# Merging a kernel's setup block into its attention block, and loading expert rows into eight buffers

**Trace summary.** How to read it: one execution, slowest core, us unless ns; L and a number is a source line. 1 busy time by engine, 2 the same in 40 slices (tenths; PEclk the granted TensorE clock), 3 DMA queues, 4 the chain that set the end, 5 groups by cost and what they waited for, 6 DMA issues and landing times. The chain is left out here.

```text
span 993.8 us, 22335 instructions
## 1 busy us (share of the span) xinstructions
PE 834.2 (84%) x8335; PEld 675.1 (68%) x8335; DVE 755.4 (76%) x2033; ACT 574.5 (58%) x1777; POOL 417.2 (42%) x368
## 2 busy tenths in 40 slices
PE   3059999998999899989998999989999989379465
PEld 0047888777877777777877777777777868356354
DVE  2646867798889888889888998798889957365345
ACT  1236776775677567666765776477657661034422
POOL 1333334334734474347535633654365322124500
PEclk8589999999999999999999999999999999798889
DMA  9440102011310211030000000000000339973286
GB/s 311 129 144 1 65 2 94 13 57 34 117 60 7 73 36 65 3 94 11 2 12 19 8 13 1 20 7 2 1 21 7 109 101 258 215 229 93 79 315 238
DMA packets 50889, 76.17 MB, mean 77 GB/s; under 512 B 10627, under 2 KB 41627, under 8 KB 50784
## 3 DMA queue, kind: packets, MB, share of 16 engines
q1 hardware_dynamic: 34448, 61.30, 19.6%
q10 hardware_dynamic: 10528, 9.37, 3.2%
q0 software_dynamic: 5808, 4.09, 1.5%
HBM read 52.59 MB, written 34.66 MB: 88 GB/s over the span
## 5 line engine op out<-in xcount | busy, mean ns | idle before, releaser
L770 ACT ACTIVATE probs<-sc,neg_max 128x256 f32<-128x256 f32 x512 | 238.0, 499 | 32.4 <-DVE neg_max L904 32.4
L724 ACT ACTIVATE probs_t<-tb 128x512 f32<-128x512 f32 x256 | 139.8, 606 | 180.2 <-PE tb L1354 180.2
L642 POOL TENSOR_TENSOR rope_a<-rope_a,rope_b 128x512 f32<-128x512 f32 x80 | 103.5, 1294 | 284.6 <-DVE rope_b L892 283.8
L898 DVE TENSOR_REDUCE row_max<-sc 128x4 f32<-128x1024 f32 x128 | 155.2, 1213 | 28.9 <-PE sc L1342 28.6
L1354 PE MATMUL tb<-ident,probs 128*128 128x128 f32 x1024 | 138.0, 277 | 1.7 <-ACT probs_t L724 0.9
L1368 PE MATMUL tb<-probs_t,v 128*64 128x256 f32 x1024 | 124.7, 386 | 0.0
L1390 PE MATMUL op<-wo,heads_t 128*128 128x256 f32 x512 | 121.2, 380 | 0.8 <-DVE heads_t L927 0.8
L1354 PEld LDWEIGHTS tb<-ident,probs 128*128 128x128 f32 x1024 | 112.2, 141 | 13.0 <-issue 4.4
L770 ACT ACTIVATION_READ_ACCUMULATOR probs<-sc,neg_max 128x1 f32 x512 | 119.4, 233 | 0.0
L1342 PE MATMUL sc<-k_t,q_t 32*128 32x256 f32 x3072 | 109.8, 288 | 0.0
L201 POOL TENSOR_TENSOR q_t<-rope_a,q_t 128x512 fp32r<-128x512 f32 x64 | 82.1, 1283 | 57.9 <-ACT q_t L746 57.8
(11 more groups left out here) (202 smaller groups left out, 1515.8 us busy)
## 6 DMA issues: line engine op xcount, KB each, us to landing
expert_rows_out<-zero SPq DMA_DIRECT2D x8, 1536.0 KB, 6.6
w_gate_up<-in_w_gate_up SPq DMA_DIRECT2D x16, 768.0 KB, 10.8
gathered<-expert_rows_out SPq DMA_DIRECT2D x8, 1536.0 KB, 8.3
w_down<-in_w_down SPq DMA_DIRECT2D x16, 384.0 KB, 12.9
expert_rows_in<-zero SPq DMA_DIRECT2D x1, 3264.0 KB, 17.1
w_raw<-in_wqkv ACTq DMA_DIRECT2D x12, 256.0 KB, 11.7
mod_b<-modulation ACTq DMA_DIRECT2D x8, 384.0 KB
rows<-expert_rows_in SPq DMA_DIRECT2D x12, 192.0 KB, 5.9
```

The costliest lines, as they stand in the source:

```text
L642: nc.gpsimd.tensor_tensor(rope_a[:, job.par], rope_a[:, job.par], rope_b[:, job.par], ALU.add).then_inc(roped, 1)
L724: nc.scalar.activation(dst, tb[bank][:, :], ACT.Copy).then_inc(drained[bank], 1)
L770: nc.scalar.activation(probs[:, par, i, h], sc[:, h, i], ACT.Exp, bias=neg_max[:, par, h, i:i + 1], accum_out=row_sum[:, par, h, i:i + 1]) ...
L898: nc.vector.tensor_reduce(row_max[:, par, heads], sc[:, heads], AX.X, ALU.max).then_inc(row_max_done, 1)
```

**Starting point.**

| what | before |
|---|---|
| median of 3 runs | 1003.65 us |
| profiled execution, own time | 995.89 us |
| its span | 993.8 us |
| TensorE matmul busy | 834.2 us (84%) |
| VectorE busy | 755.4 us (76%) |
| ScalarE busy | 574.5 us (58%) |
| GpSimd busy | 417.2 us (42%) |
| TensorE busy in the first 50 us | 7.47 us |
| TensorE busy from 300 to 700 us | 369.30 of 400 us |
| gather of `expert_rows_out` begins | 939.98 us |

**Reference program.**

```python
mod = (silu(c) @ wmod).reshape(8, 6, 1, 256)      # c: 8 x 256, wmod: 256 x 1536
sa, ca, ga, sb, cb, gb = (mod[:, i] for i in range(6))
ga, gb = (sign(g) * maximum(abs(g), 0.25) for g in (ga, gb))
h = layernorm(x) * (1 + ca) + sa
q, k = rope(h @ Wq + bq) * s, rope(h @ Wk + bk) * s      # 32 query heads, 8 key heads of 64
v = h @ Wv + bv
probs = softmax([where(abs(i - j) <= 128, q @ k.T, -1e9), sink])
x = x + ga * (probs[..., :-1] @ v @ Wo + bo)
h = layernorm(x) * (1 + cb) + sb
ids, w = grouped_topk(sigmoid(h @ gate_w), bias)  # 6 of 64 experts, 4 of 8 groups
buf[expert, slot] = h[token]                      # at most CAP = 48 slots an expert
y = (silu(buf @ w_gate) * (buf @ w_up)) @ w_down  # 256 -> 96 -> 256, for each expert
x = x + gb * (sum_j w_j * y[slot_j] + shared_expert(h))
```

**Modification.** The block `setup` is gone; its work stands in `attention`, most of it in the `start` functions. The condition is loaded turned (128 channels x 16). The shift and scale of the first sequence are computed by a product whose left operand is the condition's column repeated 128 times, so that the result stands in all 128 partitions of `op` and needs no trip through DRAM. The rest of the modulation is computed channel by channel after the first four projections, turned, and stored in DRAM in another order. Statistics of the first two tiles are taken at the start and those of the others in steps 0 to 3, with the inverse root by three Newton steps on VectorE. Weight units 0 to 5 are split in the start and units 6 to 11 in steps 0 to 4; the low part is written over the raw weights. Tiles of the first norm lie now in front of the output weights, so more expert weights belong to the first group that is loaded. At the end ScalarE loads three buffers of rows; the other five and then the keys (`meta`) are loaded by SyncE in the block of the experts, and there are eight buffers of rows. At most 13 chunks of expert weights are held.

```diff
-            proj_end = nc.sbuf_base
+                w_raw=nc.alloc_sbuf_tensor_at("w_raw", [P, NU, KM, S], F32, offset=base + NU * KM * S * 4),
...
+                h_norm=sa("h_norm", [P, NT, M]), ht_hi=sa("ht_hi", [P, KM, S], F32R), ht_lo=sa("ht_lo", [P, KM, S], F32R),
+                rope_a=sa("rope_a", [P, 2, 2, S]), rope_b=sa("rope_b", [P, 2, 2, S]),
             )
+            proj_end = nc.sbuf_base
+            k.update(wo=sa("wo", [P, H * D // P, M]))
             w = expert_weights(nc, ctx, base, proj_end)
-            setup(nc, t, k, late, xbuf, mod_dram)
...
+        SPLIT_FIRST = 6
+        def splits(n):
+            return [u for u in range(SPLIT_FIRST, NU) if {6: 0, 7: 0}.get(u, u - 7) == n]
+        def load_unit(eng, u):
+            eng.dma_start(k["w_raw"][:, u], t["wqkv"][u].rearrange("(k p) w -> p k w", p=P)).then_inc(w_in[u], 16)
@@ SyncE, attention @@
             def end():
                 sp.wait_ge(proj_done, units[NG_ALL - 3, "first"].pj + 1)
+                sp.wait_ge(lo_done, units[NG_ALL - 3, "first"].rope + 1)
...
+            def start():
+                sp.dma_start(cond_t[:].rearrange("p k b -> p (k b)"), t["c"]).then_inc(small_in, 16)
+                sp.dma_start(w_mod[:, :, 0:2 * M], wmod[:, :, 0:2 * M]).then_inc(mod_in, 16)
+                sp.dma_start(x[:, 0:NT], rows_x[:, 0:NT]).then_inc(x_in, 16)
+                sp.dma_start(ident[:], t["ident"]).then_inc(ident_in, 16)
+                for dst, src in (... seven constants ...):
+                    sp.dma_start(dst, src).then_inc(const_in, 16)
+                for u in range(4, SPLIT_FIRST):
+                    load_unit(sp, u)
+                sp.dma_start(w_mod[:, :, 2 * M:], wmod[:, :, 2 * M:]).then_inc(mod_rest_in, 16)
+                for u in range(SPLIT_FIRST, NU):
+                    load_unit(sp, u)
+                sp.dma_start(x[:, NT:], rows_x[:, NT:]).then_inc(rest_in, 16)
+                for dst, src in (... six operands of router and shared expert ...):
+                    sp.dma_start(dst, src).then_inc(late["ffn_in"], 16)
+                sp.wait_ge(mod_done, 1)
+                sp.dma_start(k["wo"][:], t["wo"].rearrange("(d p) m -> p d m", p=P)).then_inc(late["wo_in"], 16)
+                sp.wait_ge(mod_step, MOD_STEPS + 1)
+                sp.dma_start(mod_dram.rearrange("a b (h c) -> (a b h) c", h=2), mod_t[:]).then_inc(mod_out, 16)
...
@@ GpSimd, attention @@
+            def weights_lo(u):
+                pool.wait_ge(w_hi_done, u + 1)
+                split(nc.gpsimd, k["w_hi"][:, u], k["w_lo"][:, u], k["w_raw"][:, u]).then_inc(w_lo_done, 1)
@@ (in step, last) @@
+                for u in splits(n):
+                    weights_lo(u)
             def start():
-                nc.gpsimd.memset(early["meta"][:], 0.0).then_inc(meta_cleared, 1)
-                norm_modulate(0)
+                nc.gpsimd.memset(k["zero"][:], 0.0).then_inc(zeroed, 1)
+                for u in range(4):
+                    weights_lo(u)
                 for name in ("K0", "Q0"):
                     rope_add(units["start", name])
                     rope_lo(units["start", name], 0)
                 rope_add(units["start", "Q1"])
+                for u in range(4, SPLIT_FIRST):
+                    weights_lo(u)
+                nc.gpsimd.memset(early["meta"][:], 0.0)
@@ ScalarE, attention @@
             def start():
+                for u in range(4):
+                    load_unit(act, u)
+                act.wait_ge(small_in, 16)
+                nc.scalar.activation(cond_e[:], cond_t[:], ACT.Exp, scale=-1.0).then_inc(cond_exp, 1)
+                weights_hi(0)
+                weights_hi(1)
+                act.wait_ge(stat_step, STAT_STEPS)
                 norm_scale(0)
+                weights_hi(2)
+                weights_hi(3)
                 ht_high(0)
                 rope_hi(units["start", "K0"], 0)
                 rope_hi(units["start", "Q0"], 0)
                 rope_hi(units["start", "Q1"], 1)
+                for u in range(4, SPLIT_FIRST):
+                    weights_hi(u)
             def end():
...
-                for a in range(ROWS):
+                for a in range(ROWS_FIRST):
                     load_rows(act, early, xbuf, a)
-                for q in range(2):
-                    act.dma_start(early["meta"][q * PAIR_ROWS:q * PAIR_ROWS + CAP],
-                                  xbuf.rearrange("(e two s) m -> two s e m", two=2, s=CAP)[q, :, :, M:]).then_inc(early["meta_in"], 16)
@@ VectorE, attention @@
+            def first_modulate():
+                dve.wait_ge(spread, 1)
+                dve.wait_ge(h_scaled, 2)
+                nc.vector.scalar_tensor_tensor(h_norm[:], op[:, 1:2].to_broadcast((P, NT, M)), 1.0, h_norm[:], ALU.add, ALU.mult)\
+                    .then_inc(h_mult, 1)
+                dve.wait_ge(h_mult, 1)
+                nc.vector.tensor_tensor(h_norm[:], h_norm[:], op[:, 0:1].to_broadcast((P, NT, M)), ALU.add).then_inc(h_ready, 2)
@@ (in step) @@
+                if n == 0:
+                    modulations_out()
+                    dve.wait_ge(rest_in, 16)
+                if n < 3:
+                    first_stats(range(NT, B * NT)[n * 5:n * 5 + 5])
+                if n == 3:
+                    first_scales(range(NT, B * NT))
             def start():
+                condition()
+                dve.wait_ge(x_in, 16)
+                first_stats(range(NT))
+                first_scales(range(NT))
...
+                first_modulate()
+                constants_ready()
                 ht_low(0)
                 for name in ("K0", "Q0", "Q1"):
                     for part in range(4):
                         rope_product(units["start", name], part)
+                modulations()
@@ TensorE, attention @@
             def project(nb, job):
                 pe.wait_ge(ht_ready, nb + 1)
+                if nb == 0:
+                    pe.wait_ge(w_lo_done, job.u + 1)
...
             def start():
-                pe.wait_ge(preset, 1)
+                pe.wait_ge(cond_step, 3)
+                pe.wait_ge(mod_in, 16)
+                for m in range(KM):
+                    last = nc.tensor.matmul(op[:].rearrange("p i m -> p (i m)"), cond_s[:, m, 0:1].to_broadcast((P, P)),
+                                            w_mod[:, m, 0:2 * M], start=(m == 0), stop=(m == KM - 1))
+                last.then_inc(spread, 1)
+                pe.wait_ge(ident_in, 16)
                 turn_norm(0)
                 for name in ("K0", "Q0", "Q1", "V0"):
                     project(0, units["start", name])
+                pe.wait_ge(mod_rest_in, 16)
+                for a in range(6):
+                    for h in range(2):
+                        at = (a * 2 + h) * P
+                        out = op[:, 0, 0:6 * B * 2].rearrange("p (a b h) -> p a h b", a=6, h=2)[:, a, h]
+                        for m in range(KM):
+                            last = nc.tensor.matmul(out, w_mod[:, m, at:at + P], cond_s[:, m], start=(m == 0), stop=(m == KM - 1))
+                last.then_inc(mod_done, 1)
...
-ROWS = 4
+HELD = 13
+ROWS = 8
+ROWS_FIRST = 3
@@ SyncE, experts @@
+            for a in range(ROWS_FIRST, ROWS):
+                load_rows(sp, early, xbuf, a)
+            for q in range(2):
+                sp.dma_start(meta[q * PAIR_ROWS:q * PAIR_ROWS + CAP],
+                             xbuf.rearrange("(e two s) m -> two s e m", two=2, s=CAP)[q, :, :, M:]).then_inc(early["meta_in"], 16)
             sp.dma_start(own_slot[:], t["own_slot"]).then_inc(small_in, 16)
```

More of the change, by code:

```diff
@@ L151, in build @@
     ybuf = nc.dram_tensor("expert_rows_out", [B * S * K, M], F32, kind="Internal").ap()
-    mod_dram = nc.dram_tensor("modulation", [B, 6, M], F32, kind="Internal").ap()
+    mod_dram = nc.dram_tensor("modulation", [6, B, M], F32, kind="Internal").ap()
     with ExitStack() as ctx:
@@ L201, in split @@
     return dve_or_pool.tensor_tensor(lo, full, hi.bitcast(F32), ALU.subtract)
[L204 to L339, removed]
-            nc.vector.tensor_scalar_add(scales, scales, 1.0).then_inc(mod_step, 1)
-            nc.vector.tensor_scalar(sign[:], gates, 0.0, 2.0, ALU.is_ge, ALU.mult).then_inc(mod_step, 1)
-            nc.vector.scalar_tensor_tensor(size[:], gates, -1.0, gates, ALU.mult, ALU.max).then_inc(mod_step, 1)
-            dve.wait_ge(mod_step, 4)
-            nc.vector.tensor_scalar_add(sign[:], sign[:], -1.0).then_inc(mod_step, 1)
-            nc.vector.tensor_scalar_max(size[:], size[:], 0.25).then_inc(mod_step, 1)
-            dve.wait_ge(mod_step, 6)
-            nc.vector.tensor_tensor(gates, size[:], sign[:], ALU.mult).then_inc(mod_step, 2)
-            dve.wait_ge(stat_step, 2 * B * NT)
-            dve.wait_ge(std_done, 1)
-            rstd, nmr = k["rstd"], k["nmr"]
-            link(nc.vector.reciprocal(rstd[:], std[:]))
-            link(nc.vector.tensor_tensor(nwt[:], rstd[:], rstd[:], ALU.mult))
-            link(nc.vector.tensor_scalar_add(std[:], mv[:, :, 1], EPS))
```

(139 more changed lines are left out.)

55 lines of the change are left out of this document (35 added, 20 removed).

**Predicted.** It took the setup ahead of the first projection, the keys' issue and waits for rows as limits: start 35 - 6 = 29, end 12, sum 41 from 1003.65 gives 963, leaned to 959 us; range 944 to 973.

**After the run.** Faster: a run takes 3.0% less time than it did.

The changed kernel took 972.09 us (median of 4 runs, 963.6 to 973.4) against 1000.21 us (4 runs, 995.44 to 1003.78) for the kernel before: a ratio on record of 0.9704, 95% interval 0.9628 to 0.978 (the quotient of the two medians is 0.9719). That is 28.1 us less. The profiled execution took 972.1 us with a span of 969.7 us.

What follows compares the result with a forecast made beforehand.

Steps and rivals of the forecast that it cites:

- a quicker base: Whole kernel: the profiled execution was the quicker kind, so the forecast leaned from 963 down to 959 us.
- what the merged start removes: Start: first projection moves from 53.04 us to near 17 to 18 us, 35 us gone.
- the turned norm: Start: scale chain and norm at 13 us, modulation on VectorE and the transposes at 16 us.
- the splits: Start, GpSimd: 1.24 us a weight unit, four before the rope work, well inside the time before it.
- what the start gives back: Start and first steps: rest of modulation, splits, statistics and constants cost 6 us, part hidden in TensorE's idle time.
- the modulation product: Start, TensorE: the rest of the modulation, 24 small products, estimated at 3 to 4 us.
- the end: From the experts' block on: earlier opening and eight row buffers, less late keys, gain 12 us net.
- the block of the experts opening earlier: End: moving the keys' load, whose issue holds ScalarE 6.52 us, opens the block some 3 us earlier.
- the rows: End: eight buffers take away most of two waits for rows, 5.89 and 7.70 us; 10 us net.
- the late keys: End: the keys come behind five row loads, which may return 1 us.

**Why the prediction was right in kind and 13 us too low.**

**Main cause of the outcome.** The kernel got 28.1 us faster (1000.21 to 972.09 us) because the first projection no longer waits for the whole setup: it starts at 16.2 us where it started at 53.0. With this start and the early expert weights alone, and four buffers of rows and the keys loaded before the experts as in the kernel before, the kernel took 976.86 us, 0.9734 of the time before (0.9694 to 0.9773). In the traces the start is worth 13.2 us by step 63 of the changed kernel's profile and 16.4 to 22.5 us in three kernels with the same start; the end, from step 63 (the last step of attention whose scores are reduced) to the first gather, is worth 11.1 us (136.2 to 125.1), and 12.4 to 13.1 us in two kernels with the same end.

**How near it was.** The forecast was 959 us, from a gain of 41 us at a base of 1003.65 us and 4 us more for a quicker base. The base did come out 3.4 us quicker (1000.21); the gain was 28.1 us. 972.09 us lies in the range of 944 to 973 us by 0.9 us, and one of the four runs (973.4) lies outside: the direction was well founded, the place inside the range was luck.

**Right: what the merged start removes.** The prediction put the first projection at 17 to 18 us, 35 us earlier; it came at 16.2, 36.8 us earlier. The product that spreads shift and scale over all partitions, placed at 10 us, ended at 9.5; the turned norm, placed at 16, ended at 14.7; and the splits held nothing up.

**The step that failed: what the start gives back.** The prediction took 6 us in all for the rest of the modulation, splits and statistics, with 3 to 4 us for the modulation product. By step 6 it was 20.5 us (36.8 won, 16.4 left), and 12.6 to 17.4 us in three other kernels with the same start, whose clock rose earlier. Its parts, which make 19 of the 20.5 us:

- The modulation product took 10.24 us and stood wholly between the last projection and the first scores. Its 24 products are 48 instructions in the trace, each with a weight load of 128 columns for 8 columns of work, and 213 ns apart (10.24 / 48). With 22 of the 24 left out the kernel took 959.95 us, and against a kernel that keeps them and had the same clock in the last two projections the first scores came 6.2 us earlier. The prediction gave 3 to 4 us without a working; at the 112 ns between two instructions that the traces show at full clock, 48 of them would take 5.4 us (an estimate), so even the best clock would not have brought it there.
- The clock. The four projections took 16.9 us (16.21 to 33.14), each product 0.41 us, where the kernel before needed 13.3 (53.04 to 66.3), most at 0.28 us; and the first scores 1.6 us more. The prediction carried the old duration over to a stretch that now comes first and has pauses in it. In the profile with the pauses filled by idle products the four took 12.0 us; that kernel took 966.63 us, which its interval does not tell apart from 972.09.
- Step 3 grew by 3.7 us. The chain of small instructions that computes the norm's scale of 14 tiles (the inverse root by Newton steps) stood in front of the heads on VectorE, which the other engines wait for. TensorE had 3.8 of 14 us idle in an early window, and the prediction took that as room; but it is the order on VectorE that counts, not TensorE's share. Moved into VectorE's idle time during the modulation product, the chain cost nothing: step 3 went from 13.22 to 9.56 us. That kernel took 965.15 us, an interval that overlaps the changed kernel's.

**Half right: the end.** The prediction gave 12 us, 3 for the block of the experts opening earlier, 10 for the rows and minus 1 for the late keys. Measured to the gather: 11.1 us, of which 5.3 for the opening and 5.8 for the chunks. The size was near; by the traces the reason given for the opening was right for 1.2 us of it only. The keys' issue of 6.52 us in front of the barrier was the last thing before the block opened, but without it the block opened 7.64 us after the first load of rows where it took 8.83 us before; and with the keys put back there the stretch from step 63 to the first chunk stayed at 57.9 us, their issue taking 2.02 us. The larger part is when the rows can be asked for: six instead of four chunks of expert weights fit in front of the output weights and are loaded early, so the DMA engines are free when the last scatters and the first rows move (5.36 us from the last scatter to the load of rows, against 8.41 before); with four again the stretch took 61.2 us. The waits for rows on the chain did go, and came back (7.60 and 6.04 us) with four buffers; they were worth less than their sum of 13.6 us, since the chunks from the first to the gather took 73.0 us before and 67.2 after, and 70.3 with four buffers only. Kernels with the same code there range over 3.0 us (64.2 to 67.2), so how the 5.8 us divide between buffers and keys is open.

**What stays open.** The last 0.8 of the 5.3 us of the opening; 1.4 us of the loss at the start, spread over steps 0 to 2, 4 and 5; whether the fill of TensorE's pauses gains time. And why the runs of the changed kernel lie between 963.6 and 973.4 us: kernels with the same start reached step 0 at 39.9 to 47.2 us, and the traces show no difference there but the clock; the spread is of a like size, but the quick run was not the profiled one.

**What to carry to other kernels.**

When work is pulled into a stretch that starts cold, size it by the durations of a cold stretch with its pauses, and size narrow products by their instructions and weight loads, not by their columns. Idle share of the bounding engine is not room for work on another: look at what that engine must do next in order, and put loose chains where it waits anyway. When a transfer issue seems to hold a barrier, look first at what the DMA engines are busy with behind it: a long issue can be a sign of their load.

**What the runs showed of the hardware.**

- TensorE's clock at the start differs between executions of the same start. Step 0 came at 47.16, 47.24, 42.40, 41.42 and 39.93 us in five profiles whose TensorE program up to there is the same. What differs is when a product of a projection goes from 0.41 to 0.28 us. These are the two levels, 1.2 and 2.4 GHz. The Trainium skill, page "TensorE: Matmul & The Clock Gate", section "What's actually happening", says that the number of slow products at a kernel's start varies from run to run; the traces agree.
- The clock falls while TensorE is busy. In the kernel whose pauses were filled TensorE came to the 48 instructions of the modulation product at full clock and had no gap in them; they began 112 ns apart and were 213 ns apart from 30.6 us on, 2.2 us after the first. In the three other profiles that came to the whole product at full clock it fell 3.8 us after its first instruction. That the narrow products cause it is not shown, and one profile speaks against it: with 22 of the 24 left out, the clock fell at 30.6 us as well, right behind the projections (window, busy of the engines, then the granted clock, which goes from full to half):

```profile
29.00:31.00 2.00, 1.93 (x15) 1.96 (x16) 0.00 (x0) 0.67 (x2) 1.29 (x1) 0.90 0.00 0
31.00:33.00 2.00, 2.00 (x20) 1.47 (x24) 1.54 (x4) 0.99 (x2) 1.45 (x2) 0.50 0.17 34
```

- In the changed kernel the window below reads a granted clock of 1.00 while its products take 0.41 us, as at half clock. The durations have to be read, not the record, as long as no change of clock has been recorded.

```profile
16.00:28.00 12.00, 8.11 (x35) 7.61 (x36) 3.32 (x9) 1.26 (x2) 4.18 (x4) 1.00 0.97 327
```

- Small transfers land later beside a backlog of large ones. With the DMA engines 91% busy with expert weights, the first load of rows, which waits until the scatters have landed, came 8.70 us after the last scatter; with the weights asked for earlier (43% busy), 5.36 us after it.
- Small VectorE instructions with two operands in SBUF (0.17 us) took 1.29 and 1.19 us when a GpSimd `tensor_tensor` had just begun, and ended 0.04 to 0.05 us after it. The Trainium skill, page "SBUF — State Buffer", section "Who interferes with whom", says that such an instruction contends with a GpSimd instruction that reads SBUF; the trace agrees.
